# Copying the turned scan states of two tiles in one ScalarE instruction

### Which function is being tuned?

```
dA = jnp.exp(dt[..., None] * A)
dBu = (dt * u)[..., None] * Bm[:, :, None, :]

def step(h, inp):
    dA_t, dBu_t = inp
    h = dA_t * h + dBu_t
    return (h, h)

_, h_seq = lax.scan(step, h0, (dA over time, dBu over time))
y = jnp.einsum('lbin,bln->bli', h_seq, Cm)
```

### What was edited?

The two PSUM banks of the turned states become one tensor of two banks, and the four SBUF buffers become two of double width. ScalarE copies both tiles of a pair, 1024 columns, in one instruction, placed where the first of the two copies stood. The semaphore `hT_taken` counts pairs and no longer tiles. TensorE waits for the copy of the pair before ahead of the first tile of a pair, and for the pair's own copy ahead of the products with C.

```diff
--- before.py
+++ after.py
@@ -780,14 +780,14 @@
         Bq = [r.sb(f"Bq{b}", [P, QS, BLK]) for b in range(NQ)]
         Cf = r.sb("Cf", [P, NQ, NTB])
         CB = [r.sb(f"CB{b}", [P, NQ * NTB, TB]) for b in range(2)]
-        NB, NH, NT_, NA, NP = 5, 3, 4, 3, 2
+        NB, NH, NT_, NA = 5, 3, 2, 3
         dBu = [r.sb(f"dBu{b}", [P, 2, BLK]) for b in range(NB)]
         h = [r.sb(f"h{b}", [P, QS, BLK]) for b in range(NH)]
-        hT = [r.sb(f"hT{b}", [P, BLK]) for b in range(NT_)]
+        hT = [r.sb(f"hT{b}", [P, 2, BLK]) for b in range(NT_)]
         h_last = r.sb("h_last", [P, IB, STATE])
         xr = r.sb("xr", [P, TPB, D])
         dA_ps = [r.ps(f"dA_ps{i}", [P, BLK]) for i in range(NA)]
-        hT_ps = [r.ps(f"hT_ps{i}", [P, BLK]) for i in range(NP)]
+        hT_ps = r.ps("hT_ps", [P, 2, BLK])
         yT_ps = r.ps("yT_ps", [P, BLK])
         yT = [r.sb(f"yT{i}", [P, BLK]) for i in range(2)]
         A_ps, B_ps = (r.ps(f"{n}_ps", [P, BLK]) for n in "AB")
@@ -1000,10 +1000,10 @@
                     nc.scalar.copy(h_last[:, k, q * QS:(q + 1) * QS], h[U % NH][:, :, BLK - 1])\
                         .then_inc(s["kept"], 1)
 
-            def take_hT(e):
-                act.wait_ge(s["hT_full"], e + 1)
-                wait(act, "C_done", e + 1 - NT_)
-                nc.scalar.copy(hT[e % NT_][:], hT_ps[e % NP][:]).then_inc(s["hT_taken"], 1)
+            def take_hT(pair):
+                act.wait_ge(s["hT_full"], 2 * pair + 2)
+                wait(act, "C_done", 2 * (pair + 1 - NT_))
+                nc.scalar.copy(hT[pair % NT_][:], hT_ps[:]).then_inc(s["hT_taken"], 1)
 
             def take_yT(n, k):
                 G = IB * n + k
@@ -1015,11 +1015,9 @@
             act.wait_ge(s["w_in"], W_IN)
             for t in TIMES:
                 if t % 2 == 0 and 0 <= t - EVAC_LAG < ALL:
-                    take_hT(t - EVAC_LAG)
+                    take_hT((t - EVAC_LAG) // 2)
                 if 0 <= t + AHEAD < ALL:
                     make_dA(t + AHEAD)
-                if t % 2 == 0 and 0 <= t - EVAC_LAG < ALL:
-                    take_hT(t - EVAC_LAG + 1)
                 if t % QS == 0 and 0 < t <= ALL:
                     keep(t // QS - 1)
                 for k in range(IB):
@@ -1185,10 +1183,11 @@
                 U = e // QS
                 if tile == 0:
                     pe.wait_ge(s["scanned"], QS * (U + 1))
-                wait(pe, "hT_taken", e + 1 - NP)
+                if e % 2 == 0:
+                    wait(pe, "hT_taken", e // 2)
                 flat = h[U % NH][:].rearrange("p m t -> p (m t)")
                 for j in range(QS):
-                    t = nc.tensor.transpose(hT_ps[e % NP][:, j * P:(j + 1) * P], flat[:, tile * QS + j::NTB], g["ident"][:])
+                    t = nc.tensor.transpose(hT_ps[:, e % 2, j * P:(j + 1) * P], flat[:, tile * QS + j::NTB], g["ident"][:])
                 t.then_inc(s["hT_full"], 1)
 
             def times_C(e):
@@ -1198,10 +1197,10 @@
                     wait(pe, "yT_taken", G)
                 if e % BEATS == 0:
                     pe.wait_ge(s["CB_ready"], c + 1)
-                pe.wait_ge(s["hT_taken"], e + 1)
+                pe.wait_ge(s["hT_taken"], e // 2 + 1)
                 for j in range(QS):
                     t = nc.tensor.matmul(yT_ps[j * TB:(j + 1) * TB, tile * P:(tile + 1) * P],
-                                         CB[c % 2][:, q * NTB + tile * QS + j, :], hT[e % NT_][:, j * P:(j + 1) * P],
+                                         CB[c % 2][:, q * NTB + tile * QS + j, :], hT[e // 2 % NT_][:, e % 2, j * P:(j + 1) * P],
                                          start=(q == 0 and tile == 0), stop=(q == NQ - 1), skip_group_check=True)
                 t.then_inc(s["C_done"], 1)
 
```

### What did one profiled run look like?

The page is one execution under the profiler, slowest core; times in us unless marked ns, Lnnn a source line. Parts: engine busy times, 40 slices in busy tenths (PEclk is TensorE's granted clock), DMA queues, the critical chain, the costliest instruction groups (busy, mean ns, idle before and its releaser), DMA issues. The chain is left out here.

```text
span 3291.6 us, 54380 instructions
## 1 busy us (share of the span) xinstructions
PE 2659.4 (81%) x20561; PEld 2182.1 (66%) x20624; DVE 1921.7 (58%) x3154; ACT 1724.4 (52%) x3178; POOL 1366.4 (42%) x744
## 2 busy tenths in 40 slices
PE   1797957888888886998499996748888887399993
PEld 1687825665666665797389995536666666389992
DVE  7653218888888897654533334636666665533334
ACT  1542428888998896542154542226555562254540
POOL 6110019889888895111267761000000001276750
PEclk7898978999999999997599998779999996599996
DMA  6112742233323331115323224765555556223316
GB/s 247 65 46 64 212 93 58 64 91 79 74 58 68 78 79 59 39 33 193 101 86 102 86 62 133 259 165 112 110 113 113 108 99 206 83 81 105 100 49 212
DMA packets 280768, 344.02 MB, mean 105 GB/s; under 512 B 29939, under 2 KB 222325, under 8 KB 277844
## 3 DMA queue, kind: packets, MB, share of 16 engines
q1 hardware_dynamic: 262484, 297.59, 33.8%
q0 software_dynamic: 12288, 31.60, 3.0%
q10 hardware_dynamic: 5760, 11.57, 0.9%
HBM read 234.37 MB, written 108.02 MB: 104 GB/s over the span
## 5 line engine op out<-in xcount | busy, mean ns | idle before, releaser
L933 POOL TENSOR_TENSOR mam_dBu<-mam_Bq,mam_dtu 128x1024 f32<-128x1024 f32 x256 | 603.0, 2387 | 36.2 <-DVE mam_h L1094 20.5
L1094 DVE TENSOR_TENSOR_SCAN mam_h<-mam_dA_ps,mam_h_last,mam_dBu 128x512 f32<-128x512 f32 x384 | 466.1, 1266 | 63.1 <-ACT mam_dA_ps L993 42.6
L1191 PE MATMUL mam_hT_ps<-g_ident,mam_h 128*128 128x128 f32 x2048 | 330.7, 297 | 73.2 <-ACT mam_hT L1006 70.2
L1191 PEld LDWEIGHTS mam_hT_ps<-g_ident,mam_h 128*128 128x128 f32 x2048 | 272.4, 196 | 163.0 <-ACT mam_hT L1006 116.9
L993 ACT ACTIVATE mam_dA_ps<-mam_dt,g_neg_A 128x512 f32<-128x512 f32 x512 | 364.8, 713 | 19.1 <-DVE mam_h L1094 17.8
L1713 ACT ACTIVATE expert_hid_high<-expert_h_ps,expert_b 128x512 fp32r<-128x512 f32 x256 | 176.1, 688 | 352.0 <-PE expert_h_ps L98 325.4
L1006 ACT COPY mam_hT<-mam_hT_ps 128x512 f32<-128x512 f32 x512 | 307.5, 601 | 62.5 <-PE mam_hT_ps L1191 62.0
L102 DVE TENSOR_TENSOR expert_hid_low<-expert_h_ps,expert_hid_high 128x512 fp32r<-128x512 f32 x256 | 177.1, 692 | 231.8 <-ACT expert_h_ps L1713 231.8
L1339 POOL TENSOR_TENSOR route_rstd<-route_mv,g_minus_half 128x4 f32<-128x4 f32 x16 | 19.4, 1214 | 678.0 <-DVE route_mv L1355 678.0
L2269 ACT ACTIVATE att_probs<-att_S_ps,att_shift 128x256 f32<-128x256 f32 x512 | 200.6, 475 | 190.9 <-DVE att_shift L2177 187.4
L96 PE MATMUL expert_y_ps<-expert_w_high,expert_hid_high 128*128 128x256 f32 x1024 | 285.9, 279 | 0.0
(11 more groups left out here) (312 smaller groups left out, 6748.1 us busy)
## 6 DMA issues: line engine op xcount, KB each, us to landing
mam_Bq<-bc_T SPq DMA_DIRECT2D x32, 1024.0 KB, 12.9
att_Kw<-k_parts SPq DMA_DIRECT2D x128, 256.0 KB, 4.9
proj_T<-inp_o SPq DMA_DIRECT2D x16, 1024.0 KB, 6.1
done<-g_zeros SPq DMA_DIRECT2D x32, 512.0 KB, 7.7
expert_w<-in_fc_T_dram SPq DMA_DIRECT2D x16, 1024.0 KB, 5.1
expert_w<-in_fc_dram SPq DMA_DIRECT2D x16, 1024.0 KB, 5.7
att_qz<-q_parts SPq DMA_DIRECT2D x128, 128.0 KB, 5.5
mam_hs<-proj_T SPq DMA_DIRECT2D x8, 1030.0 KB, 6.1
```

The lines of the kernel that those rows point to most:

```text
L933: nc.gpsimd.tensor_tensor(dBu[b // 2 % NB][:], Bq[q][:, m:m + 2, :], dtu[:, k:k + 1, :].to_broadcast([P, 2, BLK]), ALU.mult)\
L1094: nc.vector.tensor_tensor_scan(h[U % NH][:, m, :], dA_ps[b % NA][:], dBu[b // 2 % NB][:, m % 2, :], first, ALU.mult, ALU.add).then_inc(s[" ...
L1191: t = nc.tensor.transpose(hT_ps[e % NP][:, j * P:(j + 1) * P], flat[:, tile * QS + j::NTB], g["ident"][:])
```

### What were the times without the change?

| what | value |
|---|---|
| median of 3 runs | 3295.17 us (3292.82 to 3295.32) |
| profiled execution | 3293.37 us |
| its span | 3291.6 us |
| scan stage (turned-state copies) | 497.3 to 1288.0 us of the span |
| busy from 480 to 1300 us | PE 711, DVE 693, ACT 718, POOL 710 us of 820 |
| granted TensorE clock from 580 to 1180 us | 0.98 |

### Did it help?

The kernel now needs 0.69% more time.

| kernel | median | lowest to highest |
|---|---|---|
| before | 3293.99 us | 3292.73 to 3295.32, 4 runs |
| changed | 3316.80 us | 3314.21 to 3317.17, 4 runs |

The ratio is 1.0069, with a 95% interval of 1.0056 to 1.0081: the change costs 22.8 us. The profiled execution took 3316.99 us, its span is 3315.2 us, 23.6 us more than before. The first and last copies start at 499.0 and 1312.0 us, against 497.3 and 1288.0 us, so 22.3 us of the loss arose inside the scan stage.

The account below looks back on a forecast made before the run. The prediction took ScalarE as nearest to setting the pace in a scan stage with every engine nearly full. It set 13 us won against 10 us for late exponentials, said half the gain was left, and gave 3290 us, range 3266 to 3315 us.

Parts of the forecast that it names:

- The price of the copy: ScalarE in the scan stage: one copy of 1024 columns takes about 1.01 us, where two copies sum to 1.20 us.
- The gain of ScalarE: Scan stage: a pair costs 2.15 us by starts instead of 2.20 us, 13 us over 256 pairs, at most 45 us.
- The late exponential: After the first copy: exponential 0.43 us later, felt by VectorE perhaps three times in each of eight blocks, 10 us lost.
- the lost double buffer: Copy and transposes through both banks: loop of 2.2 us, under two scans of about 2.5 us, so mostly hidden.
- The strongest other side: Where TensorE is late, ScalarE waits for both tiles: 27 us over some 50 waits, 3309 us; slower had chance 0.34.

### Why was the prediction wrong?

The forecast was 3290 us with a range up to 3315 us; the change took the kernel from 3293.99 to 3316.80 us. The main cause of the 22.8 us is the hand-over by pair. Two PSUM banks that were filled and emptied in turn became one buffer, which TensorE may refill only when all of it is copied and ScalarE may copy only when all of it is turned. With two 512-column copies next to each other and a hand-over by tile the kernel took 3294.89 us; with the same copies and the waits on both sides for the pair it took 3320.09 us.

- **The price of the copy: right.** It was forecast at 1.01 us, with the next instruction 0.91 us behind its start. The trace has 1014 ns and 0.91 us (628.46 to 629.37 us). The Trainium skill gives, in "ScalarE: Activation LUTs", section "What ACT_TABLE_LOAD costs", 186 ns plus 0.833 ns a column for an ACTIVATE with immediate scale and bias. An estimate from that page for 1024 columns is 1039 ns; the copy, which the trace names COPY, took 25 ns less.
- **The gain of ScalarE, 13 us: not seen.** It needs a ScalarE that sets the pace. With the waits by pair but two copies of 512 columns instead of one of 1024 the kernel took 3320.09 us, so the single instruction is worth 3.3 us by the medians, and not certainly that. In the long runs of scans 1.17 us apart, VectorE set the pace and nothing could be won. Two figures of the forecast don't follow from its own terms: 0.19 us less busy time at each of 256 pairs is 49 us at most and not 45 us, and 13 us won less 10 us lost gives about 3292 us and not 3290 us.
- **The late exponential, 10 us: wrong as a sum.** With the second copy moved ahead of the exponential, and nothing else, the time was unchanged (3294.89 us, ratio 1.0001). The delay itself was there where TensorE was late: the scan came 0.48 us later behind the first transpose than in the kernel before. But the loss at these places was won back in other beats.
- **The step that failed: the lost double buffer was put at nothing.** The prediction held that the loop of copy and transposes takes 2.2 us, less than the two scans of a pair, and so stays hidden. The loop was priced with transposes that start as soon as the copy ends and run at the full clock. That holds in part of a block: with the clock kept up by unused products, the copies behind silu started 2.27 and 2.33 us apart and the scans had no gap. Where TensorE was late with other products, the path from the first transpose to the scan grew from 1.93 to 2.81 us. It was 2.41 us with only the copies moved together, and 2.87 us with the waits for the pair added to that. Behind silu, ScalarE's block-wide activation through which TensorE stands still, the transposes took 1.97 us and the loop 3.07 us, when two scans take about 2.4 us (7.16 us for six), and not 2.5 us. Making TensorE alone wait for the pair, with the copies left apart and in their old places, cost 18.1 us.
- **The strongest other side was the right mechanism, too small.** It said that ScalarE would wait for both tiles where TensorE is late, 27 us less 13 us, and gave 3309 us. ScalarE's waits for TensorE did grow, from 59.9 to 82.5 us, in 80 waits and not 50. What was missing is TensorE's own wait for the whole copy, and the 13 us set against the loss did not come. How much of the loss each of these explains was not measured.

The fallen clock widened the gaps behind silu, and with four unused products in TensorE's idle time they closed: the changed kernel took 3303.39 us. But the same products made the kernel before faster by 12.8 us as well, to 3282.75 us, so most of the loss stands at the full clock too. The clock may carry two to eight us of it: 22.8 us became 20.6 us by the medians, and 21.3 us became 13.6 us between the first and last scan of the profiled executions. Which share of the 22.8 us each of the two waits has is open: they act on each other, and ScalarE's wait for the pair was not run alone. Nor was the late exponential taken away while the waits are by pair. A single instruction with two pairs of banks wasn't tried either, as the stage has no banks left: it holds three for dA, two for the turned states and one each for yT, A and B, eight in all. Eight banks a partition is what the Trainium skill gives in "PSUM — Partial Sum Buffer", section "Specifications (TRN2)".

### What carries over to other kernels?

When two instructions are fused, look at what the buffers between the engines become. Two banks copied in one instruction are one buffer, and each side then waits for all of the other's work. Do not price such a loop by its best case against the mean pace: take the loop where the producer is late or its clock is down. Try the coarser waits first with the old instructions: here one changed line, TensorE's wait, showed a loss of 18.1 us by itself.

The Trainium skill's "PSUM — Partial Sum Buffer", section "PSUM bank collisions raise a hardware error", tells the reader to guard PSUM with semaphores by bank and quadrant (by bank is its simple version), not by address. The kernel before guards bank by bank, and with the two copies next to each other that hand-over kept it at 3294.89 us; no run here shows a collision.

### What did the runs show of the hardware?

A copy over two PSUM banks by ScalarE has no extra price that shows: 1014 ns for 1024 columns, against 602 ns for 512 in one bank, 412 ns more, where a step from 256 to 512 columns within a bank took 214 ns (586 less 372), so 512 more columns about 428 ns.

Four products per block that nobody uses, 3.70 us of TensorE's time while it waits for silu, made the kernel before 12.8 us faster (3282.75 against 3295.59 us). The granted clock over the whole span rose from 0.908 to 0.914. This was not expected, since its scans ran without a gap behind silu either way. Between the first and the last scan the profiled executions differ by 6.0 us, and 5.0 us of that lie in beats 24 to 27 of the six middle blocks, right behind the six scans without a gap. First the kernel before, then the one with the four products:

```profile
629.26 1.63 PE L1155 MATMUL mam_B_ps<-mam_w_x,mam_u 128*128 128x96 f32 x8
...
633.02 0.58 ACT L1006 COPY mam_hT<-mam_hT_ps 128x512 f32<-128x512 f32 x1 [0.90 <-PE mam_hT_ps L1191]
```

```profile
627.79 1.03 PE L1155 MATMUL mam_B_ps<-mam_w_x,mam_u 128*128 128x96 f32 x8
...
630.95 0.59 ACT L1006 COPY mam_hT<-mam_hT_ps 128x512 f32<-128x512 f32 x1 [0.36 <-PE mam_hT_ps L1191]
...
632.23 1.28 DVE L1094 TENSOR_TENSOR_SCAN mam_h<-mam_dA_ps,mam_h_last,mam_dBu 128x512 f32<-128x512 f32 x1 [0.52 <-ACT mam_dA_ps L993]
```

At the fallen clock the products of the next projection took 1.63 us and not 1.03 us, the transposes came later, ScalarE's copy waited 0.90 us and not 0.36 us, and the scan behind it stood still for 1.51 us (up to 634.30 us) and not 0.52 us. That chain is read from the traces and not isolated by a run. The rest of the 11.3 us of span lies behind the last scan, where the edit changes nothing, and stays open.
